# Neighbourhood maximum on one core: loading x in five-node pieces from ScalarE's queue

**Profile.** One profiled execution on the slowest core, in us unless ns is written; L12 is line 12 of the kernel. 1 busy time (PEld: TensorE's weight loads), 2 busy tenths in 40 slices (PEclk: granted clock), 3 DMA queues, 4 the chain that ended last, 5 costly groups with the idle time before them and its releaser, 6 DMA issues.

```text
span 7526.0 us, 124310 instructions
## 1 busy us (share of the span) xinstructions
PE 5897.0 (78%) x34171; PEld 3541.0 (47%) x34583; DVE 6182.6 (82%) x7168; ACT 4948.5 (66%) x7899; POOL 18.9 (0%) x35
## 2 busy tenths in 40 slices
PE   0499998998898989998999898854477767677766
PEld 0144443443444444444444344422476766677766
DVE  0688887888888988988898888853799998989897
ACT  0577675776666766766677666632577777777776
POOL 1000000000000000000000000000000000000000
PEclk9999999999999999999999999976788889888888
DMA  0233332332333333333333233310221122121221
GB/s 28 65 95 95 90 92 72 93 93 80 90 90 88 95 85 88 97 91 88 90 95 94 81 90 86 89 35 14 84 61 61 61 61 63 59 64 59 64 61 59
DMA packets 310996, 573.54 MB, mean 76 GB/s; under 512 B 34956, under 2 KB 168800, under 8 KB 310128
## 3 DMA queue, kind: packets, MB, share of 16 engines
q1 hardware_dynamic: 310256, 565.24, 26.4%
HBM read 422.60 MB, written 141.43 MB: 75 GB/s over the span
## 4 chain that ended last, share of the span: by engine, by line
PE 35%; DVE 29%; issue 24%; ACT 4%; DVEq 4%; SPq 3%; DMA 1%; ACTq 0%; another core or an unknown queue 0%
PE ps L621 25%; DVE best L791 7%; DVE wts L906 4%; PE ps L710 3%; DVE best L799 3%; DVE wts L941 3%; SPq L275 2%; DVE sel_all L780 2%; DVE best L809 2%; DVE wts L911 2%; PE ps L702 2%; ACT pen L517 2%; ACT wts L511 2%; PE ps L603 2%; PE ps L612 1%
## 5 line engine op out<-in xcount | busy, mean ns | idle before, releaser
L621 PE MATMUL ps<-sel_all,parts 128*128 128x512 bf16 x15312 | 3782.0, 385 | 215.9 <-DVE best L791 173.4
L791 DVE TENSOR_TENSOR best<-best,ps 128x1024 f32<-128x1024 f32 x2048 | 2472.8, 1214 | 369.8 <-issue 199.5
L621 PEld LDWEIGHTS ps<-sel_all,parts 128*128 128x128 bf16 x15600 | 1474.8, 99 | 1924.8 <-issue 219.0
L426 ACT ACTIVATE code<-ps 128x512 bf16<-128x512 f32 x1050 | 623.6, 594 | 1107.5 <-PE ps L612 1010.9
L702 PE MATMUL ps<-identf,wts 128*128 128x128 f32 x4096 | 593.0, 295 | 672.9 <-DVE wts L941 671.4
L710 PE MATMUL ps<-hid,wT 128*128 128x128 f32 x8192 | 1062.0, 289 | 1.8 <-ACT wT L531 0.9
L710 PEld LDWEIGHTS ps<-hid,wT 128*128 128x128 f32 x8192 | 1029.5, 206 | 6.1 <-ACT wT L531 5.6
L421 ACT ACTIVATE adj_t<-ps 128x512 bf16<-128x512 bf16 x1050 | 613.8, 585 | 366.6 <-PE ps L603 366.6
L702 PEld LDWEIGHTS ps<-identf,wts 128*128 128x128 f32 x4096 | 505.1, 153 | 713.6 <-DVE wts L941 608.3
L409 ACT ACTIVATE adj_b<-adj_i 128x635 bf16<-128x635 int32 x844 | 615.1, 729 | 179.5 <-DMA adj_i<-in_adj 169.7
L780 DVE TENSOR_SCALAR sel_all<-code,cap_k 128x2560 bf16<-128x2560 bf16 x833 | 732.0, 879 | 0.0
(11 more groups left out here) (136 smaller groups left out, 2874.7 us busy)
## 6 DMA issues: line engine op xcount, KB each, us to landing
adj_i<-in_adj SPq DMA_DIRECT2D x848, 317.5 KB, 3.3
pen_scratch<-pen_o SPq DMA_DIRECT2D x844, 158.8 KB, 3.3
pen<-pen_scratch SPq DMA_DIRECT2D x256, 512.0 KB, 3.8
x_all<-in_x SPq DMA_DIRECT2D x13, 317.5 KB
m_x<-in_x SPq DMA_DIRECT2D x16, 256.0 KB, 2.6
dcol<-d_scratch SPq DMA_DIRECT2D x1, 4096.0 KB, 11.9
out_x<-x_all SPq DMA_DIRECT2D x4, 1024.0 KB, 7.5
counts<-code SPq DMA_DIRECT2D x209, 5.0 KB
```

The lines of the kernel that those rows point to most:

```text
L621: last = pe.matmul(dst, parts[:, part, blk, :], picked, start=(part == 0), stop=(part == 2))
L791: dve.tensor_tensor(acc, acc, got, ALU.max).then_inc(pair_kept[p], 1)
```

**Old kernel.**

| what | value |
|---|---|
| median of 3 runs | 7538.55 us |
| the profiled execution, its span | 7527.65 us, 7526.0 us |
| VectorE, TensorE, ScalarE busy in the span | 82%, 78%, 66% |
| SyncE's issues of x | 3.3 to 183.5 us |
| first adjacency issue of group 1 | 198.8 us |
| splitting of x on ScalarE and VectorE | 233.7 to 280.5 us |
| first transposes of the main loop | 297.7 us |
| PE, DVE, ACT busy from 300 to 700 us | 366, 349, 276 us |

**Reference program.**

```python
# x: 8192 x 128 f32; adj: 8192 x 8192 int32, symmetric, about 1 in 128 set, diagonal set
def layer0(X, adj):                       # maximum over the neighbours, per feature
    mask = adj != 0
    vals = max(where(mask[:, :, None], X[None, :, :], neg), axis=1)
    return where(any(mask), vals, 0)
x = layernorm(x + layer0(x, adj))
h = x @ W                                 # then graph attention over the same adj
e = leaky_relu((h @ a_src)[:, None] + (h @ a_dst)[None, :], 0.2)
att = softmax(where(valid, e, NEG), axis=1)
attention = where(att >= 1e-4, att, 0) * valid.sum(axis=1)[:, None]
x = layernorm(x + elu(h + attention @ h))
```

**Modification.** The loads of x go to ScalarE's queue, and a partition takes five consecutive nodes instead of one node out of each of five stretches of 127; the converts read the adjacency with the same order, so block b of a group holds every fifth node. The splitting of x is woven between the codes of groups 0 and 1 on ScalarE, and VectorE's third part is taken one group late. The first memset covers one column of `adj_b` only, and the fill of x's row 0 moves from GpSimd to VectorE.

```diff
-            for g in range(GROUPS):
-                sp.dma_start(x_all[1:P, g * BLOCKS:(g + 1) * BLOCKS, :],
-                             x[START[g]:START[g] + GCOLS, :].rearrange("(b p) f -> p b f", p=BJ)
-                             ).then_inc(x_loaded[g], 16)
...
-            step(pool.memset(adj_b[:, :, :, :, :], 1.0))
+            step(pool.memset(adj_b[:, :, :, :, 0:1], 1.0))
...
-            pool.memset(x_all[0:1, :, :], FAR).then_inc(row_clear, 1)
...
         def _(act):
+            for g in range(GROUPS):
+                act.dma_start(x_all[1:P, g * BLOCKS:(g + 1) * BLOCKS, :],
+                              x[START[g]:START[g] + GCOLS, :].rearrange("(p b) f -> p b f", b=BLOCKS)
+                              ).then_inc(x_loaded[g], 16)
             act.wait_ge(const_ready, 1)
...
                 act.activation(adj_b[:, two_apart[g], t, :, 1:P],
-                               adj_i[:, t, :].rearrange("p (b j) -> p b j", j=BJ),
+                               adj_i[:, t, :].rearrange("p (j b) -> p b j", b=BLOCKS),
                                ACT.Sign).then_inc(converted, 1)
...
+            act.wait_ge(row_clear, 1)
+
+            def high_part(g):
+                blocks = slice(g * BLOCKS, (g + 1) * BLOCKS)
+                act.wait_ge(x_loaded[g], 16)
+                act.activation(parts[:, 0, blocks, :], x_all[:, blocks, :], ACT.Copy).then_inc(hi_ready, 1)
+
+            def middle_part(g):
+                blocks = slice(g * BLOCKS, (g + 1) * BLOCKS)
+                act.wait_ge(rest_ready, g + 1)
+                act.activation(parts[:, 1, blocks, :], x_all[:, blocks, :], ACT.Copy).then_inc(mid_ready, 1)
+
+            split = 0
             for g in range(2):
                 for t in range(TILES):
                     convert(g, g, t)
                 for q in range(BLOCKS):
                     take_transposed(g * BLOCKS + q, g * BLOCKS + q)
+                    high_part(split)
                     take_code(g * BLOCKS + q, g, q)
+                    if split > 0:
+                        middle_part(split - 1)
+                    split += 1
             for t in range(TILES):
                 convert(2, 2, t)
+            for g in range(split, GROUPS):
+                high_part(g)
+                middle_part(g - 1)
+            middle_part(GROUPS - 1)
             sum_excess(0)
...
-            for g in range(GROUPS):
-                blocks = slice(g * BLOCKS, (g + 1) * BLOCKS)
-                act.wait_ge(x_loaded[g], 16)
-                act.wait_ge(row_clear, 1)
-                act.activation(parts[:, 0, blocks, :], x_all[:, blocks, :], ACT.Copy).then_inc(hi_ready, 1)
-                act.wait_ge(rest_ready, g + 1)
-                act.activation(parts[:, 1, blocks, :], x_all[:, blocks, :], ACT.Copy).then_inc(mid_ready, 1)
...
         def _(dve):
+            dve.memset(x_all[0:1, :, :], FAR).then_inc(row_clear, 1)
+            dve.wait_ge(row_clear, 1)
...
+            def last_part(g):
+                blocks = slice(g * BLOCKS, (g + 1) * BLOCKS)
+                dve.wait_ge(rest_ready, g + 1)
+                dve.wait_ge(mid_ready, g + 1)
+                dve.tensor_tensor(parts[:, 2, blocks, :], x_all[:, blocks, :], parts[:, 1, blocks, :], ALU.subtract
+                                  ).then_inc(last_ready, 1)
...
-                dve.wait_ge(mid_ready, g + 1)
-                dve.tensor_tensor(parts[:, 2, blocks, :], x_all[:, blocks, :], parts[:, 1, blocks, :], ALU.subtract
-                                  ).then_inc(lo_ready, 1)
+                if g > 0:
+                    last_part(g - 1)
+            last_part(GROUPS - 1)
```

More of the change, by code:

```diff
@@ L159, in resnorm_graph_kernel @@
         lo_ready = sem("lo_ready")
+        last_ready = sem("last_ready")
         rest_ready = sem("rest_ready")
@@ L725, in _ @@
         def _(dve):
+            dve.memset(x_all[0:1, :, :], FAR).then_inc(row_clear, 1)
+            dve.wait_ge(row_clear, 1)
             dve.wait_ge(const_ready, 1)
-            dve.wait_ge(row_clear, 1)
+            def last_part(g):
[4 more added lines that the diff above has]
+                                  ).then_inc(last_ready, 1)
             for g in range(GROUPS):
@@ L733, in _ @@
                                   ).then_inc(lo_ready, 1)
-                dve.wait_ge(lo_ready, 2 * g + 1)
+                dve.wait_ge(lo_ready, g + 1)
                 dve.wait_ge(hi_ready, g + 1)
@@ L767, in _ @@
             dve.wait_ge(gone_step, 6)
-            dve.wait_ge(lo_ready, 2 * GROUPS)
+            dve.wait_ge(last_ready, GROUPS)
             for part in (0, 2):
```

**Estimate beforehand.** The prediction took the set-up to be bound by the thirteen loads of x on one DMA engine. 86 us won there less 38 us for more extra rounds gave 48 us saved: 7490 us, range 7400 to 7555.

**Outcome.** Change in run time: +0.61%.

The changed kernel takes 7583.75 us (median of four runs; 7578.37 to 7587.25) against 7538.43 us: ratio 1.0061, interval 1.0044 to 1.0079. It is 45 us slower.

What follows compares the result with a forecast made beforehand.

Steps and rivals of the forecast that it cites:

- 86 us won in the set-up: Set-up before the main loop: with x loaded sooner, the loop starts at about 211 us instead of 297.7, 86 us earlier.
- 38 us lost to more extra rounds: Main loop: new blocks bring 24 more extra rounds at 1.6 us each, 38 us lost.
- the count of extra rounds: Main loop: about 345 extra rounds for any cutting, give or take 21, from the reference's density, against 321 before.
- the price of a round: Main loop: each extra round costs 1.6 us, VectorE's 0.41 and 0.68 us plus about 0.5 us of waits.
- a danger without a price: Converts of the adjacency: a slower strided read would push towards a slower kernel; no size or separate chance given.
- stayed on one engine: Set-up, loads of x: 127 partitions still use one DMA engine; spreading over all, one chance in eight, would save 205 us.
- the estimate, 12.6 us a load against 13.5: Set-up, loads of x: pieces of 2,560 bytes move at 24 GB/s, 325 KB in 13.5 us, thirteen loads in 175 us.
- in the shadow of the loads: Set-up: ScalarE's converts, codes and ten of the splittings run while x is loading; no separate size given.
- where the prediction had 190: Set-up: x has landed at some 190 us, from 175 us of loads plus about 15 us of adjacency loads.
- the 21 us of the prediction: Set-up's end: the stretch from the last minimum to the loop took 21 us before and stays so.

**Why the prediction was wrong.**

The prediction was 7490 us, 48 us faster; the measured 7583.75 us is 45 us slower. It named 86 us won in the set-up and 38 us lost to more extra rounds. The set-up's sign was right and its size 14 us too high; the count of extra rounds was right, 343 where it gave 345; the price of a round was the step that failed. The prediction charged 1.6 us for each of 24 more extra rounds; the runs showed 4.1 us for each round behind a block's first, and 30 more of those. That the count came out within 2 is partly luck, as the prediction itself gave it 21 either way and the kernel before stood 24 below the same estimate.

**The main cause: later rounds of a block, 30 more of them at 4.1 us.** The change makes each block of every fifth node, so another set of neighbours falls into each block. A block with more than five neighbours for some destination takes extra rounds, in number the sum of what its destinations have beyond five. The total went from 321 to 343. But the total is not what costs. With rounds limited to one per block, 254 remained in the kernel before and 246 in the changed one: 67 rounds lie behind a block's first before the change, 97 after it. Leaving them out took 278.5 us and 395 us out of the two loops and brought these within 12 us of each other (4379.3 and 4391.4 us, where the full loops are 4657.8 and 4786.4 us). The difference of the two savings, 116.5 us, is the loop's loss but for 12 us.

**Why the price was wrong.** The prediction divided VectorE's busy and idle time in all rounds by all rounds: 1.6 us, with 0.5 us of waits where the rows give 0.6, so 1.7 us and 41 us in all by its own method. That mean mixes two kinds. The first round of a block has its selection made early, and its gather follows the fifth block's gather at once. A later one does not overlap: VectorE keeps the maximum, then selects, then TensorE gathers, and TensorE's next work waits behind. TensorE's rows in the timeline of the changed kernel (start, duration, idle time before) show a block with three rounds:

```profile
239.94 0.81 PE L635 MATMUL ps<-sel_x,parts 128*128 128x512 bf16 x3
243.77 0.82 PE L635 MATMUL ps<-sel_x,parts 128*128 128x512 bf16 x3 [3.02 <-DVE sel_x L824]
246.35 1.46 PE L635 MATMUL ps<-sel_x,parts 128*128 128x512 bf16 x3 [1.76 <-DVE sel_x L824]
...
248.03 4.91 PE L635 MATMUL ps<-sel_all,parts 128*128 128x512 bf16 x12
...
253.87 2.75 PE L635 MATMUL ps<-sel_all,parts 128*128 128x512 bf16 x12
```

The first gather needs no wait. The second and third start 3.8 and 2.6 us after the one before, with 3.02 and 1.76 us of idle TensorE. And the third's three matmuls take 1.46 us instead of 0.81, and the twelve of the regular gathers behind them 4.91 us instead of the 2.75 us of the next twelve: the granted clock fell behind the waits. Windows of the same kernel from 241 us show it (busy us of PE, PEld, DVE, ACT, POOL, then clock, DMA share, GB/s):

```profile
241.00:252.00 11.00, 6.47 (x20) 2.56 (x21) 4.99 (x8) 3.24 (x5) 0.00 (x0) 0.71 0.16 45
252.00:262.00 10.00, 10.00 (x56) 4.84 (x55) 8.49 (x10) 7.14 (x14) 0.00 (x0) 0.98 0.22 55
```

A stretch with two waits for later rounds was granted 0.71, part of it at the lower of TensorE's two levels (1.2 against 2.4 GHz); the stretch behind it 0.98. Over the whole loop the clock was 0.97 before the change and 0.96 after it, and 1.00 and 0.99 with later rounds left out.

What the 4.1 us consist of can be read where the later rounds are left out. The regular gathers of the kernel before, without and with the limit of one extra round:

```profile
L621 PE MATMUL ps<-sel_all,parts 128*128 128x512 bf16 x15312 | 3782.0, 385 | 215.9 <-DVE best L791 173.4 <-DVE best L788 19.4 <-issue 1.9
L621 PE MATMUL ps<-sel_all,parts 128*128 128x512 bf16 x15312 | 3730.8, 381 | 250.1 <-DVE best L791 207.0 <-DVE best L788 22.4
```

Without its 67 later rounds, TensorE's idle time before the extra gathers fell from 187.8 to 7.5 us, which is 2.7 us a later round; in the changed kernel it fell from 273.3 to 7.0 us, again 2.7 us each. The extra gathers themselves fell from 280.1 to 201.6 us, 1.2 us each, and the regular ones, as many in both, by 51.2 us, 0.8 us each: slower at the lower clock of that loop (0.97 against 1.00). The three come to 310.0 us, more than the 278.5 us of the loop, because other waits grew in turn, that before the regular gathers by 34.2 us.

**What the slower convert does.** Reading the adjacency with a stride of five int32 took the convert from 729 to 1359 ns, on 844 tiles. A prediction that had added this up as 530 us of ScalarE would have been wrong too: with an instruction of 646 ns behind every convert of the kernel before, the kernel took 7535.98 us against 7537.27 us, because ScalarE had waited 992 us for TensorE's ranks and then waited 597 us. Strided reads put into ScalarE's other instruction cost the loop 14 us and the whole kernel 20 us. The 12 us left between the two loops limited to one extra round are of that size, but no run splits them; eight fewer first rounds are in them as well. The prediction named this cost as a danger without a price; it is real and small.

**The set-up: 72 us won, 86 predicted.** The loads of x stayed on one engine, as the prediction said: 26 GB/s at a DMA share of 0.06 with 127 partitions. The pieces moved a little faster than the estimate, 12.6 us a load against 13.5. What failed is the sentence that ScalarE's converts and codes run in the shadow of the loads. The chain of waits in the set-up of the changed kernel (start, length, what):

```profile
120.60 12.60 ACTq L401
133.23 12.60 ACTq L401
145.94 1.28 ACT L409
147.24 1.33 ACT adj_b L409
...
207.13 0.75 ACT parts L459
207.97 0.83 DVE parts L748
208.79 2.86 DVE low_p L763
```

ScalarE's queue issues the loads, and each issue is held while an earlier load moves, so ScalarE's first convert starts at 147.2 us. Everything it has to do before the loop then stands in one row behind the issues: 79 us until 226. The data itself came sooner than forecast: the first load had landed by 19.9 us, and twelve more at 12.6 us give an estimate of 171 us for the last, where the prediction had 190. From there to the loop it took some 55 us and not the 21 us of the prediction; that the error came out as only 14 us is luck, since the two misses partly cancel. With the converts fast again (the old blocks put back in the convert alone) the loop started at 218.9 us, 79 us earlier than before the change, so 7 of the 14 us are the slower converts. That kernel took 7452.59 us, 85 us less than the 7537.27 us of the kernel before. So the set-up's part of the change is a gain, and the new blocks turned it into a loss.

**What stays open.** That the new blocks have 97 later rounds and the old ones 67 is a property of this input. The density of the adjacency gives an estimate of about 85 for any cutting (345 rounds over about 260 blocks with at least one), so the old blocks stood on the cheap side and the new ones on the dear side; no other input was run.

Many of these rounds are also needless, by the code. One round takes the next neighbour of all 512 destinations of a chunk at once, so a block needs only as many rounds as the largest excess among its destinations, while the kernel runs the sum. Counted over the reference's input, where the sums are the 321 and 343 of the traces, the largest excesses add up to 293 and 296: 28 of the 67 later rounds before the change and 47 of the 97 after it gather nothing new. No run measured a kernel that counts its rounds so.

**What to carry to other kernels.**

Where work depends on the data, price it by its kinds before taking a mean: a round that overlaps and a round that stops two engines differed so much here that the total count said little, and a run with the dear kind left out measures it at once. A change of layout that only permutes data can move such work; read its distribution, not its sum. ScalarE, with the thirteen loads first in its program, did nothing else until the last issue ended at 145.8 us; look at what an engine has to do itself before giving it long transfers to issue.

**What the runs showed of the hardware.**

A ScalarE instruction on 128x635 int32 took 729 ns with contiguous reads and 1359 ns with a stride of 20 bytes, and 3035 ns when it read in sequence and wrote bf16 with a stride of 256 bytes. The Trainium skill, "SBUF — State Buffer", in the section "Door 1: The DMA port swizzle", says that SBUF is accessed in lines of 16 bytes and that every access to a new line pays; the order of the three durations agrees with it, though no run here shows the lines themselves; the strided write cost the most.

Fewer and larger pieces did not free the issuing queue: with 635 pieces of 512 bytes to a load an issue held SyncE's queue for 15.0 us in the kernel before, with 127 of 2,560 bytes one held ScalarE's for 12.6 us in the changed one. In both cases that is the time of one load on one engine (22 GB/s at a DMA share of 0.07 of sixteen engines, and 26 GB/s at 0.06).
